# Early root table, norms inverted in two parts, whole-image loads and a store in four parts

**Profile.** How to read it: one execution, slowest core, us unless ns; L and a number is a source line. 1 busy time by engine, 2 the same in 40 slices (tenths; PEclk the granted TensorE clock), 3 DMA queues, 4 the chain that set the end, 5 groups by cost and what they waited for, 6 DMA issues and landing times. The chain is left out here.

```text
span 724.7 us, 30033 instructions
## 1 busy us (share of the span) xinstructions
PE 569.7 (79%) x13364; PEld 499.4 (69%) x13364; DVE 314.4 (43%) x835; ACT 266.7 (37%) x606; POOL 207.6 (29%) x266
## 2 busy tenths in 40 slices
PE   4995950379987889767999827999976589999973
PEld 3773740368877767547999726888864379999972
DVE  5354679335655434633111073688784421111102
ACT  5234431114434533231222223566653134444422
POOL 5235470001107730102443200222223023344320
PEclk9996685559995555558999955699995569999996
DMA  4000120310008590111111025920002011111105
GB/s 121 2 0 8 38 52 0 71 22 0 0 0 318 146 217 19 61 62 29 43 41 39 29 87 149 324 102 2 3 2 76 13 29 34 45 44 39 40 28 175
DMA packets 32173, 45.49 MB, mean 63 GB/s; under 512 B 4723, under 2 KB 25460, under 8 KB 32100
## 3 DMA queue, kind: packets, MB, share of 16 engines
q1 hardware_dynamic: 25996, 35.88, 16.9%
q0 software_dynamic: 4768, 7.87, 3.9%
q10 hardware_dynamic: 1336, 0.71, 0.4%
HBM read 30.46 MB, written 10.32 MB: 56 GB/s over the span
## 5 line engine op out<-in xcount | busy, mean ns | idle before, releaser
L1117 PE MATMUL ps<-xTb,w1sb 96*128 96x128 f32 (+1 forms) x552 | 67.9, 280 | 0.0
L1117 PEld LDWEIGHTS ps<-xTb,w1sb 96*128 96x128 f32 (+1 forms) x552 | 66.0, 197 | 0.0
L157 PE MATMUL ps<-ident,XN 128*96 128x128 f32 x96 | 28.0, 430 | 28.6 <-DVE XN L131 28.6
L1197 DVE TENSOR_TENSOR yob<-ps,b2b 128x192 f32<-128x192 f32 x23 | 8.2, 357 | 93.5 <-PE ps L1127 93.5
L1127 PE MATMUL ps<-W,hTb 128*128 x276 | 48.5, 326 | 0.0
L560 PE MATMUL ps<-KV,Xp 32*32 32x32 f32 x1632 | 19.4, 203 | 36.4 <-DVE Xp L660 35.6
L1474 POOL TENSOR_TENSOR sc<-sc,wsm 128x768 f32<-128x768 f32 x16 | 23.6, 1473 | 78.3 <-DVE wsm L1560 78.3
L560 PEld LDWEIGHTS ps<-KV,Xp 32*32 32x32 f32 x1632 | 17.7, 115 | 40.4 <-issue 40.4
L1117 PE MATMUL ps<-xTa,W 97*128 97x128 f32 (+1 forms) x384 | 45.5, 274 | 0.0
L1127 PEld LDWEIGHTS ps<-W,hTb 128*128 128x128 f32 x276 | 44.4, 190 | 0.0
L1117 PEld LDWEIGHTS ps<-xTa,W 97*128 97x128 f32 (+1 forms) x384 | 44.2, 191 | 0.0
(11 more groups left out here) (283 smaller groups left out, 1303.1 us busy)
## 6 DMA issues: line engine op xcount, KB each, us to landing
W<-in_L_ffn_w SPq DMA_DIRECT2D x32, 576.0 KB, 18.5
A<-row SPq DMA_DIRECT2D x16, 102.0 KB
tT<-in_x SPq DMA_DIRECT2D x16, 96.0 KB, 3.4
b2b<-in_L_ffn_b SPq DMA_DIRECT2D x2, 768.0 KB, 17.2
y_a<-zeros SPq DMA_DIRECT2D x1, 1536.0 KB
xn_a<-XN SPq DMA_DIRECT2D x4, 384.0 KB, 2.5
XN<-y_a SPq DMA_DIRECT2D x4, 384.0 KB, 4.2
xn_b<-XN SPq DMA_DIRECT2D x4, 384.0 KB, 3.0
```

Source lines behind the costliest of these rows:

```text
L157: ins = pe.transpose(c.ps[0:HALF, i % 4, hf * P:(hf + 1) * P], c.XN[:, i, hf * HALF:(hf + 1) * HALF], c.ident[:, :])
L1117: ins = pe.matmul(c.ps[:, self.H_BANK + 2 * s + f // 3, (f % 3) * P:(f % 3 + 1) * P], w1, self.xT[0:K, s, hf, :], start=(hf == 0), stop=(h ...
L1197: v.tensor_tensor(dst[:, s:s + 1, :], c.ps[:, self.Y_BANK + s:self.Y_BANK + s + 1, 0:D], self.b2[:, bass.ds(e, 1), :], ALU.add).then_inc(s ...
```

**Old kernel.**

| what | value |
|---|---|
| time, median of 3 runs | 724.52 us (721.33 to 730.62) |
| time of the profiled execution | 726.55 us |
| its span | 724.7 us |
| mean granted TensorE clock | 0.79 |
| TensorE busy with matmuls | 569.7 us (79%) |
| VectorE / ScalarE / GpSimd busy | 314.4 / 266.7 / 207.6 us |

**Computes.**

```python
x = x + _L0_conv_ref(_ln_c(x), ...)      # norm over channels, then the delta rule:
    t = x.reshape(B, C, L).transpose(0, 2, 1)
    q = l2norm(heads(silu(t @ Wq)))      # z * rsqrt(sum(z * z over 16) + 1e-6)
    k = l2norm(heads(silu(t @ Wk)))
    v = heads(silu(t @ Wv))
    beta = sigmoid(t @ Wb)
    ...                                  # chunks of 16 tokens, triangular solve, y = o @ Wo
t = _to_tokens(x); t = t + _L0_ffn_ref(_ln_t(t), ...)   # 8 experts, with a capacity
x = x + _L1_conv_ref(_ln_c(x), ...)      # attention in windows of 8x8
t = _to_tokens(x); t = t + _L1_ffn_ref(_ln_t(t), ...)   # 8 experts
return _from_tokens(t, x)                # back to (8, 192, 16, 16)
```

**Patch.**

- ScalarE runs one `Sqrt` on a column of `rstd` (overwritten later) after it has issued the transfers of the projection weights and before its first copy; the transfers of `Wo` and `coords` are issued after the root over the variances.
- The sums of squares are guarded (+1e-6), rooted and inverted in two parts, blocks 0 to 3 and blocks 4 to 15. The scaling of blocks 0 to 3 waits for the first part alone.
- Each image of x is loaded by one transfer in place of two.
- `Store` issues its transfers after every four blocks (two images), eight in place of two.

```diff
--- before.py
+++ after.py
@@ -221,6 +221,7 @@
                 "eye_set", "consts", "x_turned", "x_copied", "stats_done", "std_ready", "xn_ready", "xn_turned", "xn_copied",
                 "projected", "taken", "squared", "summed", "rooted", "scaled", "kq_turned", "kq_taken", "kq_done", "odd_done",
                 "row_ready", "kq_read", "x_zero", "nb_ready", "placed", "inverse", "bm_done", "masks"))
+        guarded, inverted = c.sem("f_guarded"), c.sem("f_inverted")
         xc = c.tT
         block = scope.enter_context(nc.Block())
         X_BANK, XN_BANK, PROJ, KQT, KQ = 0, 2, 4, 0, 2
@@ -229,9 +230,7 @@
         @block.sync
         def _(sp):
             for b in range(B):
-                for hf in range(2):
-                    sp.dma_start(xc[0:HALF, hf, b * L:(b + 1) * L], x[b, hf * HALF:(hf + 1) * HALF].rearrange("c h w -> c (h w)"))\
-                        .then_inc(x_loaded[b], 16)
+                sp.dma_start(xc[0:HALF, :, b * L:(b + 1) * L], x[b].rearrange("(f c) h w -> c f (h w)", f=2)).then_inc(x_loaded[b], 16)
             for i in range(I):
                 sp.wait_ge(row_ready, i + 1)
                 sp.dma_start(A[8 * i:8 * i + 8, :, :], row[:, i % RING, :]).then_inc(row_sent[i % RING], 16)
@@ -274,7 +273,7 @@
                     g.wait_ge(summed, i - 1)
                 g.tensor_tensor(sq[:, i % 2, :], qkv[:, i, 0:2 * D], qkv[:, i, 0:2 * D], ALU.mult).then_inc(squared, 1)
             for i in range(I):
-                g.wait_ge(rooted, 2)
+                g.wait_ge(inverted, 1 if i < GROUP else 2)
                 qk = qkv[:, i, 0:2 * D].rearrange("p (h d) -> p h d", d=HD)
                 if i >= 2:
                     g.wait_ge(kq_turned, i - 1)
@@ -290,7 +289,7 @@
             pe.wait_ge(eye_set, 1)
             for i in range(I):
                 if i % 2 == 0:
-                    pe.wait_ge(x_loaded[i // 2], 32)
+                    pe.wait_ge(x_loaded[i // 2], 16)
                 if i >= 2:
                     pe.wait_ge(x_copied, i - 1)
                 for hf in range(2):
@@ -374,22 +373,25 @@
             for n, w in enumerate(weights):
                 a.dma_start(W[:, :, n * D:(n + 1) * D] if n < 3 else W[:, :, 3 * D:], w.rearrange("(f c) o -> c f o", f=2))\
                     .then_inc(c.w0_loaded, 16)
-            a.dma_start(Wo[:, :, :], wo_in.rearrange("(f c) o -> c f o", f=2)).then_inc(c.wo_loaded, 16)
-            for w in range(2):
-                a.dma_start(coords[w * WL:(w + 1) * WL, :], coords_in[:, w * WL // 2:(w + 1) * WL // 2]).then_inc(c.coords_loaded, 16)
+            a.wait_ge(eye_set, 1)
+            a.activation(rstd[:, 0:1], c.ident[:, 0:1], ACT.Sqrt)
             for i in range(I):
                 a.wait_ge(x_turned, i + 1)
                 a.copy(c.X[:, i, :], c.ps[:, X_BANK + i % 2, 0:D]).then_inc(x_copied, 1)
             a.wait_ge(stats_done, 1)
             a.activation(rstd[:, :], rstd[:, :], ACT.Sqrt).then_inc(std_ready, 1)
+            a.dma_start(Wo[:, :, :], wo_in.rearrange("(f c) o -> c f o", f=2)).then_inc(c.wo_loaded, 16)
+            for w in range(2):
+                a.dma_start(coords[w * WL:(w + 1) * WL, :], coords_in[:, w * WL // 2:(w + 1) * WL // 2]).then_inc(c.coords_loaded, 16)
             for i in range(I):
                 b0 = PROJ + 2 * (i % 2)
                 a.wait_ge(projected, i + 1)
                 a.activation(qkv[:, i, 0:2 * D], c.ps[:, b0, 0:2 * D], ACT.Silu)
                 a.activation(qkv[:, i, 2 * D:3 * D], c.ps[:, b0 + 1, 0:D], ACT.Silu)
                 a.activation(beta[:, i, :], c.ps[:, b0 + 1, D:D + NH], ACT.Tanh, scale=0.5).then_inc(taken, 1)
-            a.wait_ge(summed, I + 1)
-            a.activation(ss[:, :, :], ss[:, :, :], ACT.Sqrt).then_inc(rooted, 1)
+            for n, part in enumerate((slice(0, GROUP), slice(GROUP, I))):
+                a.wait_ge(guarded, n + 1)
+                a.activation(ss[:, part, :], ss[:, part, :], ACT.Sqrt).then_inc(rooted, 1)
             for i in range(I):
                 a.wait_ge(kq_turned, i + 1)
                 if i >= 2:
@@ -448,12 +450,17 @@
                     take_xn(i + 2)
                 v.wait_ge(squared, i + 1)
                 v.reduce_sum(ss[:, i, :], sq[:, i % 2, :].rearrange("p (h d) -> p h d", d=HD), AX_X).then_inc(summed, 1)
+                if i == GROUP:
+                    v.wait_ge(summed, GROUP)
+                    v.tensor_scalar(ss[:, 0:GROUP, :], ss[:, 0:GROUP, :], 1e-6, None, ALU.add).then_inc(guarded, 1)
             v.wait_ge(summed, I)
-            v.tensor_scalar(ss[:, :, :], ss[:, :, :], 1e-6, None, ALU.add).then_inc(summed, 1)
+            v.tensor_scalar(ss[:, GROUP:, :], ss[:, GROUP:, :], 1e-6, None, ALU.add).then_inc(guarded, 1)
+            v.wait_ge(rooted, 1)
+            v.reciprocal(ss[:, 0:GROUP, :], ss[:, 0:GROUP, :]).then_inc(inverted, 1)
+            v.wait_ge(rooted, 2)
+            v.reciprocal(ss[:, GROUP:, :], ss[:, GROUP:, :]).then_inc(inverted, 1)
             v.wait_ge(taken, I)
             ch.link(v.tensor_scalar(beta[:, :, :], beta[:, :, :], 0.5, 0.5, ALU.mult, ALU.add))
-            v.wait_ge(rooted, 1)
-            v.reciprocal(ss[:, :, :], ss[:, :, :]).then_inc(rooted, 1)
             three = lambda ap: ap.rearrange("p (g h) m -> p g h m", g=3)
             for i in range(I):
                 r = i % RING
@@ -1605,11 +1612,13 @@
             a.copy(self.xo[:, :, i * P:(i + 1) * P], self.c.ps[0:HALF, i % 4, 0:2 * P].rearrange("c (f p) -> c f p", f=2)).then_inc(self.copied, 1)
 
     def sync(self, sp):
-        sp.wait_ge(self.copied, I)
-        for hf in range(2):
-            sp.dma_start(self.out.rearrange("b (f c) h w -> f c b (h w)", f=2)[hf],
-                         self.xo[:, hf, :].rearrange("c (b l) -> c b l", b=B)).then_inc(self.stored, 16)
-        sp.wait_ge(self.stored, 16 * 2)
+        for n in range(I // GROUP):
+            sp.wait_ge(self.copied, (n + 1) * GROUP)
+            images = slice(n * GROUP // 2, (n + 1) * GROUP // 2)
+            for hf in range(2):
+                sp.dma_start(self.out.rearrange("b (f c) h w -> f c b (h w)", f=2)[hf][:, images, :],
+                             self.xo[:, hf, :].rearrange("c (b l) -> c b l", b=B)[:, images, :]).then_inc(self.stored, 16)
+        sp.wait_ge(self.stored, 16 * 2 * (I // GROUP))
 
 
 W2_AT, W1_AT, B2_AT = 133024, 169888, 219040
```

**Effect.** The kernel now needs 1.2% less time.

The changed kernel takes 717.39 us, the median of four runs (714.08 to 718.87), against 726.39 us for the kernel before, the median of four runs (721.33 to 730.62). The ratio is 0.988, with a 95% interval of 0.9839 to 0.9921: about 8.7 us less. The profiled execution of the changed kernel took 714.08 us with a span of 712.2 us, and the one of before 726.55 us with a span of 724.7 us. The two spans lie 12.5 us apart, more than the medians do, and the profiled execution of the changed kernel is the fastest of its four, so the pair must be read with care.

A forecast was written before the change was run, and what follows sets the result against it. The prediction took the front as a serial relay between engines, with the final store also on the path. Gains of 1.5, 2.6 and 3.7 us sum to 7.8, less half a microsecond: 724.5 - 7.3 gives 717.2 us, range 712 to 723.

The forecast's parts named there:

- The store, said to gain 3.7 us: Kernel's end: three quarters sent earlier leave 0.39 MB after the last copy, 1.25 us instead of 5.0; about 3.7 gained.
- The norms, said to gain 2.6 us: After the last sum of squares: only 0.65 us of reciprocal and a 0.3 us guard precede the first scaled block.
- The front, said to gain 1.5 us: Kernel's start: early root's table load advances the copies by about 1.0 us and spares the variances' root a 0.5 wait.
- That the transpose-and-copy relay and not the transfers sets the pace after the first pair: Kernel's start: the relay, not image transfers, paces the copies after the first pair, so they advance by about 1.0 us.
- The half microsecond taken off for six more issues and larger transfers: Deduction from the summed gain: six further issues, and doubled image transfers that may delay the first pair, cost 0.5 us.
- The granted clock, feared to cost 15 us: TensorE's 569.7 us of work: mean clock 0.77 instead of 0.79 adds about 15 us, giving 732; slower by over 2% 0.03.
- the three links: Places on the serial path said to shorten: front 1.5 us, norms 2.6 us and, at the very end, store 3.7 us.

**Why the prediction was right.**

The forecast was 717.2 us, from 712 to 723, and a change within 2%; measured were 717.39 us and a ratio of 0.988 (0.9839 to 0.9921). The main cause is that serial work was taken off three waits that everything behind them stands on. Measured as distances at these places the traces give 3.4 us at the store, 2.6 us at the norms of q and k, and 1.3 us at the front, 7.3 us in sum, against 8.7 us timed (5.7 to 11.7 by the interval). The largest is the store: with it alone the kernel before went to a ratio of 0.9944 (0.9908 to 0.998), 4.1 us, and with all but the store the ratio was 0.9932 (0.9891 to 0.9973), 4.9 us. The two make up 9.0 us. The timed runs don't separate the norms from the front. That the forecast missed the median by only 0.2 us is luck: executions of the kernel before lie up to 9.3 us apart, its median of three runs, 724.5 us, became 726.4 with the fourth, and two of the terms had the right size by reasoning that failed in part.

- **The store, said to gain 3.7 us: right in size, measured 3.4, and wrong in the bytes.** The reasoning was that only a quarter of 1.57 MB, 0.39 MB, is left after the last copy, 1.25 us of moving instead of 5.0. Left were 0.70 MB in the changed kernel (177 to 180 GB/s over 3.9 us) and 0.84 to 0.99 MB in the four others that store in eight transfers, since the transfers of the earlier tiles were still on their way. From the last copy to the end it took 8.25 us in the mean of three kernels that store in two transfers and 4.47 us in the mean of five that store in eight, 3.8 us less. From the issue of the last loads ahead of the store, those of y, to the end the same means are 18.84 and 15.43, 3.4 us less. The 0.4 us between was lost ahead of the last copy in two of the five alone, those whose granted clock in the last 5 us before its end was 0.62 and 0.64 and not 0.76 or more. From the last issue at 709.72 to the end at 712.2 it is 2.5 us. The Trainium skill, DMA: Bandwidth & Descriptors, section Anatomy of one DMA, gives a transfer of the GpSimd path a fixed cost of about 2.0 us whatever its size, most of it after the last byte. This trace has SyncE's queue, another path, and 2.2 to 3.2 us from the issue to the landing of one of the eight transfers, the moving included; which part comes after the last byte no run here shows.
- **The norms, said to gain 2.6 us: right at the place.** A quarter of the reciprocal, 0.75 us, took the place of 2.55 us ahead of the first scaled block (0.65 was forecast), and the first root ran while VectorE still summed. In all eight kernels the distance from the last sum to the first scaled block is 1.63 or 1.64 us with two parts and 4.18 to 4.24 with one. The timed totals don't confirm it: with the norms alone changed the ratio was 0.9975 (0.9943 to 1.0008), and with the rest of the change but the norms in one part it was 0.9873 (0.9801 to 0.9945), not above the 0.988 of the whole change.
- **The front, said to gain 1.5 us: right in size, 1.3, and wrong in mechanism.** The reciprocal over the variances started at 15.41 to 16.34 in three kernels with the front of before and at 14.33 to 14.64 in three with the whole new front, 15.80 and 14.48 in the mean. The failed step is that ScalarE loads a table "once the first transpose is there" and that the early square root takes that load out of the copies. The load at 4.54 stood behind seven transfers that ScalarE issued until 4.52; that x landed at 4.51 was a coincidence that read like a cause. In two more executions with that front the first transpose started at 4.24 and 4.33 and the load at 4.55 each time. With the early root taken out again, but the transfers of `Wo` and the coordinates still issued late, the load ran at 2.78 and stood ahead of nothing. Moving these three issues behind the root over the variances goes with a first copy at 4.96 instead of 5.84. The early root itself is worth the second load: 0.45 us, from the start of the last copies to the reciprocal (2.20 and 1.75 us), close to the 0.5 of the forecast. The Trainium skill, ScalarE: Activation LUTs, section Table sets, says that cheap functions such as copy are in every set; the trace agrees, with sixteen copies between the early root at 4.07 and the root at 14.08 and no load among them. Not all of the 1.3 us is shown to go on: at the last sum of squares the same kernels are 0.9 us apart in the mean (57.22 and 56.30), and the nearest two 0.2 us (56.95 and 56.77), as TensorE's matmuls leave half pace at another time in each, between 21 and 24 us.
- **That the transpose-and-copy relay and not the transfers sets the pace after the first pair: wrong at the start.** It was read from a kernel in which the load covered the transfers. With x in sixteen transfers again and the rest of the change kept, the first copy was early, at 4.96, but the second pair waited 1.51 us for x and the reciprocal started at 15.44 instead of 14.33, within what the front of before gives without the second load (14.96 to 15.89). So the earlier first copy alone didn't bring the lead at the variances. The later transfers and the eight whole-image loads were not run alone, and how the lead divides between them stays open.
- **The half microsecond taken off for six more issues and larger transfers** wasn't seen at the front: the first transposes started at 4.10 to 4.95 in four kernels with x in eight transfers and at 4.24 to 4.51 in four with sixteen. At the store no loss of that kind is shown either.
- **The granted clock, feared to cost 15 us: didn't.** Its mean was 0.795 in the profiled execution and 0.79 before.

The 12.5 us between the two profiled spans are not the change's gain. 1.3, 2.6 and 3.3 us of them are the three links of that pair; the remaining 5.2 us also part executions of one and the same program. In the pair they lie in three places: 1.0 us near 23 us, 1.6 us from 77 to 86 us, and 2.7 us near 590 us, each where TensorE's matmuls run at half pace in one execution and at full pace in the other. The kernel before, with nothing altered ahead of its last 20 us, reached the loads of y at 705.84 in one execution and at 701.57 in another; the changed kernel reached them at 696.66, and at 704.73 with only its store put back.

**What to carry to other kernels.**

Look at what stands ahead of a wait in its own engine's queue before naming what it waits for: transfers that an engine issues hold up its table load and its first work, and those that nobody needs soon can go behind that work. An earlier start of one engine pays only if its input is there: here the copies needed the faster loads of x too. A reduction over all blocks between two stages can be split so that the next stage's first block waits for its own part only. A result should leave in parts while it is made; count on more than the last part's bytes behind the last copy (0.7 to 1.0 MB here, not 0.39). Where executions of one kernel differ by more than the change is worth, judge each part by a distance between two nearby instructions in the trace, not by the difference of two spans.

**What the runs showed of the hardware.**

The place where the granted clock returns to full differs between executions of one program by several microseconds, and with it the time. From 81 to 86 us it was 0.53 in the kernel before and 1.00 in the same kernel with only its store changed, which comes some 620 us later. A like step lies near 22 us. The timeline of the kernel before:

```profile
22.15 2.49 PE L316 MATMUL ps<-W,tT 96*128 96x384 f32 x4
```

and of the kernel with the store alone changed:

```profile
22.48 1.46 PE L316 MATMUL ps<-W,tT 96*128 96x384 f32 x4
```

Four matmuls of the same shape take 2.90 us in both kernels just before (at 17.68 and 18.35) and 1.45 to 1.46 us from 25.40 and 24.68 on, the ratio of TensorE's two levels, 1.2 and 2.4 GHz. In the kernel before the ones shown lie across the step, in the other behind it. The Trainium skill, TensorE: Matmul & The Clock Gate, Part 1, says that the number of slow matmuls at the start varies from run to run of one kernel; these rows agree, with 1.03 us of difference for the same four matmuls of the same program. The windows of both kernels give a granted clock of 1.00 from 16 to 22 us, where the durations show half pace; for this first stretch the durations are to be believed and not that figure.

Nor does a TensorE that is busy by the profile run at full speed for that. The kernel before in one long stretch, TensorE alone (us, busy, PEclk, DMA share, GB/s):

```profile
220.00:330.00 110.00, 90.18 (x2580) 0.50 0.46 135
```

The engine was busy for 82% of these 110 us and was granted half its speed throughout.
